# Two of sixteen attention jobs score in plain 32 bits, with a key tile of their own, in a two-layer cross-attention kernel

### What does this kernel compute?

```python
B, Q, S1, S2 = (4, 32, 256, 256)      # x is (4, 256, 256) here
D, H, K, F = (256, 16, 128, 1024)

def _cross_attention(q_in, kv_in, wq, bq, wk, bk, wv, bv, wo, bo, bias_k, bias_v):
    b, q_len, _ = q_in.shape
    t = kv_in.shape[1]
    qh = (q_in @ wq + bq).reshape(b, q_len, H, K)
    kh = (kv_in @ wk + bk).reshape(b, t, H, K)
    vh = (kv_in @ wv + bv).reshape(b, t, H, K)
    kh = jnp.concatenate([kh, jnp.broadcast_to(bias_k, (b, 1, H, K))], axis=1)
    vh = jnp.concatenate([vh, jnp.broadcast_to(bias_v, (b, 1, H, K))], axis=1)
    logits = jnp.einsum('bqhk,bthk->bhqt', qh, kh) / scale
    weights = jax.nn.softmax(logits, axis=-1)
    ctx = jnp.einsum('bhqt,bthk->bqhk', weights, vh).reshape(b, q_len, H * K)
    return ctx @ wo + bo

def _forward(...):
    x = x + _cross_attention(_layer_norm(x, ...), xf_1, ...)
    x = x + _cross_attention(_layer_norm(x, ...), xf_2, ...)
    h = _layer_norm(x, ...)
    return x + gelu(h @ w_fc1 + b_fc1) @ w_fc2 + b_fc2
...
```

### Which lines change?

Jobs 8 and 15 multiply plain float32 queries with plain float32 keys: one product of 257 columns a head in place of three passes of 258. Their queries go to Of (used before by the last output alone), and ScalarE writes them once; VectorE's low part is dropped. Their keys are copied by VectorE from PSUM to a new tile plain_keys, and ScalarE's high part is dropped. GpSimd copies the learned key's column to the same tile. The warm-up's zeros are 128 x 128 in that tile, in plain float32, instead of 128 x 512 in float32r of their own.

```diff
@@ -55,6 +55,7 @@
+PLAIN = (8, 15)
@@ -159,7 +160,8 @@
-        zeros, ones = sb("zeros", [P, 512], F32R), sb("ones", [1, Q])
+        plain_keys, ones = sb("plain_keys", [P, HG, T1]), sb("ones", [1, Q])
+        zeros = plain_keys[:, 0, 0:P]
@@ -250,6 +252,14 @@
+        def split_up_to(G):
+
+            return sum(g not in PLAIN for g in range(G + 1))
+
+        def queries_out(G):
+
+            return (q_hi, G + 1) if G in PLAIN else (q_lo, split_up_to(G))
+
@@ -393,7 +403,7 @@
-            pool.memset(zeros[:, :].bitcast(F32), 0.0).then_inc(zeroed, 1)
+            pool.memset(zeros, 0.0).then_inc(zeroed, 1)
@@ -435,6 +445,12 @@
+
+            def plain_learned_keys(G):
+
+                pool.wait_ge(scored, NG + 1 if G > NG else NG)
+                col1 = over_columns(lk[:, G * HG:(G + 1) * HG], HG, 1)
+                pool.tensor_copy(plain_keys[:, :, S:T1], col1).then_inc(lk_plain, 1)
@@ -504,6 +520,7 @@
             learned_keys(1)
+            plain_learned_keys(PLAIN[0])
             split_wkv(LATE_SPLITS[0])
             deviation(1)
@@ -513,6 +530,7 @@
                 if G == NG:
+                    plain_learned_keys(PLAIN[1])
                     grouped_keys()
@@ -565,6 +583,8 @@
             def key_hi(J):
+                if J in PLAIN:
+                    return
@@ -607,7 +627,7 @@
-                    ins = act.activation(Qh[G % 2][:, h, :], Qb[:, h * Q:(h + 1) * Q], ACT.Identity,
+                    ins = act.activation((Of if G in PLAIN else Qh[G % 2])[:, h, :], Qb[:, h * Q:(h + 1) * Q], ACT.Identity,
                                          bias=col(layer, g * HG + h))
@@ -797,12 +817,19 @@
             def key_lo(J):
-                dve.wait_ge(k_hi, J + 1)
                 i = J % RING * HG
+                if J in PLAIN:
+                    dve.wait_ge(k_done, J + 1)
+                    dve.wait_ge(scored, NG + 1 if J > NG else NG - 1)
+                    dve.tensor_copy(plain_keys[:, :, 0:S], Kb[:, :, :]).then_inc(k_lo, 1)
+                    return
+                dve.wait_ge(k_hi, split_up_to(J))
@@ -797,12 +817,19 @@
             def query_lo(G):
+                if G in PLAIN:
+                    return
@@ -1110,13 +1137,18 @@
             def scores(G):
-                pe.wait_ge(q_lo, G + 1)
+                pe.wait_ge(*queries_out(G))
                 pe.wait_ge(k_lo, G + 1)
                 pe.wait_ge(lk_ready, G // NG + 1)
+                if G in PLAIN:
+                    pe.wait_ge(lk_plain, PLAIN.index(G) + 1)
...
                 for h in range(HG):
+                    if G in PLAIN:
+                        ins = pe.matmul(Sb[h][:, 0:T1], Of[:, h, :], plain_keys[:, h, :], start=True, stop=True)
+                        continue
                     ins = three(Sb[h][:, 0:TP], [q[G % 2][:, h, :] for q in (Qh, Ql)],
                                 [k[:, G % RING * HG + h, :] for k in (keys_hi, keys_lo)], True, True)
@@ -1191,7 +1223,7 @@
             for _ in range(WARM):
-                pe.matmul(Sb[0][:, :], zeros[:, 0:P], zeros[:, :], start=True, stop=True)
+                pe.matmul(Sb[0][:, 0:P], zeros, zeros, start=True, stop=True)
```

More of the change, by code:

```diff
@@ L220, in build @@
         k_done, v_done, k_hi, k_lo, v_out = sem("k_done"), sem("v_done"), sem("k_hi"), sem("k_lo"), sem("v_out")
-        lk_hi = sem("lk_hi")
+        lk_hi, lk_plain = sem("lk_hi"), sem("lk_plain")
         ln_step, var_ready, rstd_step, rstd_ready = sem("ln_step"), sem("var_ready"), sem("rstd_step"), sem("rstd_ready")
@@ L1102, in query @@
                 if G >= 1:
-                    pe.wait_ge(q_lo, G)
+                    pe.wait_ge(*queries_out(G - 1))
                 for h in range(HG):
@@ L1140, in sum_values @@
                 if G == LAST:
-                    pe.wait_ge(q_lo, GROUPS)
+                    pe.wait_ge(*queries_out(LAST))
                 for h in range(HG):
@@ L1232, in _ @@
                 if G == NG - 1:
-                    pe.wait_ge(q_lo, NG)
+                    pe.wait_ge(*queries_out(NG - 1))
                     turn_x(1)
```

### What does the profiler show before the change?

The page is one execution under the profiler, slowest core; times in us unless marked ns, Lnnn a source line. Parts: engine busy times, 40 slices in busy tenths (PEclk is TensorE's granted clock), DMA queues, the critical chain, the costliest instruction groups (busy, mean ns, idle before and its releaser), DMA issues.

```text
span 155.9 us, 3643 instructions; the slowest of 8 cores (155.4 to 155.9 us)
## 1 busy us (share of the span) xinstructions
PE 147.7 (95%) x1248; PEld 136.9 (88%) x1248; DVE 104.1 (67%) x330; ACT 105.7 (68%) x280; POOL 88.6 (57%) x97
## 2 busy tenths in 40 slices
PE   6799999999999999999999999999999999699990
PEld 5489999999999989999999999999998998477650
DVE  0278878977858767475689877887733018999943
ACT  3146966786595968526594978677428857999950
POOL 4046655272552828956249575990006999999300
PEclk9999999999999999999999999999999999999998
DMA  5999999999783759971995343189200000000000
GB/s 146 218 294 326 342 335 344 321 344 229 244 271 118 289 183 267 275 249 26 197 310 139 117 139 105 37 211 282 111 4 0 0 0 2 2 4 0 4 0 34
DMA packets 8946, 25.42 MB, mean 163 GB/s; under 512 B 1120, under 2 KB 1376, under 8 KB 8672
## 3 DMA queue, kind: packets, MB, share of 16 engines
q1 hardware_dynamic: 8928, 25.19, 53.3%
HBM read 25.05 MB, written 0.13 MB: 162 GB/s over the span
## 4 chain that ended last, share of the span: by engine, by line
PE 79%; DVE 10%; DMA 4%; issue 3%; ACT 2%; SPq 1%; DVEq 0%; ACTq 0%
PE Ob L1145 9%; PE Qb L1108 9%; DVE wqo_ring L968 6%; PE Kb L1050 5%; PE Kb L1051 5%; PE Kb L1052 5%; PE PTb L1131 4%; PE Vb L1050 4%; PE Vb L1052 4%; PE Vb L1051 4%; DMA wkv_ring<-wkv_dram 4%; PE Sb L1050 3%; PE Sb L1051 2%; PE Sb L1052 2%; PE Wb L1050 2%
## 5 line engine op out<-in xcount | busy, mean ns | idle before, releaser
L425 POOL TENSOR_TENSOR wkvl<-wkv_ring,wkvh 128x1024 fp32r<-128x1024 f32 (+1 forms) x15 | 33.1, 2206 | 35.5 <-ACT wkvh L594 32.3
L631 ACT ACTIVATE prob<-Sb,nmax 128x257 f32<-128x257 f32 x32 | 15.0, 474 | 12.9 <-DVE nmax L784 12.9
L573 ACT ACTIVATE keys_hi<-Kb 128x512 fp32r<-128x512 f32 x16 | 9.7, 606 | 14.2 <-PE Kb L1052 11.6
L1050 PE MATMUL Vb<-wkvh,cTl 128*128 128x256 f32 x60 | 17.9, 299 | 0.0
L1050 PE MATMUL Kb<-cTh,wkvl 128*128 128x256 f32 x60 | 17.4, 290 | 0.0
L1145 PE MATMUL Ob<-PT,values 128*128 128x128 f32 x124 | 16.8, 278 | 0.4 <-ACT PT L639 0.3
L1108 PE MATMUL Qb<-hT,wqo_ring 128*128 128x128 f32 x128 | 16.9, 275 | 0.0
L1051 PE MATMUL Kb<-cTl,wkvh 128*128 128x256 f32 x60 | 16.9, 281 | 0.0
L1052 PE MATMUL Kb<-cTh,wkvh 128*128 128x256 f32 x60 | 16.8, 281 | 0.0
L1051 PE MATMUL Vb<-wkvl,cTh 128*128 128x256 f32 x60 | 16.8, 280 | 0.0
L1052 PE MATMUL Vb<-wkvh,cTh 128*128 128x256 f32 x60 | 16.8, 280 | 0.0
(11 more groups left out here) (213 smaller groups left out, 457.0 us busy)
## 6 DMA issues: line engine op xcount, KB each, us to landing
wkv_ring<-wkv_dram SPq DMA_DIRECT2D x12, 768.0 KB, 7.1
wqo_ring<-wq_dram SPq DMA_DIRECT2D x16, 256.0 KB, 6.5
wqo_ring<-wo_dram SPq DMA_DIRECT2D x16, 256.0 KB, 6.5
wkv_ring<-w_dram SPq DMA_DIRECT2D x2, 1024.0 KB, 9.5
wkv_ring<-wkv_dram SPq DMA_DIRECT2D x7, 256.0 KB, 7.8
wkv_ring<-wkv_dram SPq DMA_DIRECT2D x2, 512.0 KB, 8.1
rows<-rows_dram SPq DMA_DIRECT2D x1, 704.0 KB, 8.9
gw<-gw_dram SPq DMA_DIRECT2D x1, 640.0 KB, 7.5
```

Of the source, the lines that this page charges most:

```text
L425: pool.tensor_tensor(wkvl[i][:, part], wkv[J % RAW_KV][:, part], wkvh[i][:, part].bitcast(F32), ALU.subtract).then_inc(wkv_lo, 1)
L573: act.activation(keys_hi[:, i:i + HG, 0:S], Kb[:, :, :], ACT.Copy).then_inc(k_hi, 1)
L631: act.activation(prob[:, h, :], Sb[h][:, 0:T1], ACT.Exp, bias=nmax[:, h:h + 1], accum_out=sums[:, h:h + 1]).then_inc(exp_done, 1)
L1050: pe.matmul(out, w_lo, m_hi, start=first, stop=False)
```

### What were the times without the change?

| | |
|---|---|
| time, median of 3 runs | 157.75 us (157.59 to 158.05) |
| profiled execution, its own time | 157.81 us |
| its span, slowest core | 155.9 us |
| PE busy | 147.7 us (95%) |
| PEld busy | 136.9 us (88%) |
| DVE busy | 104.1 us (67%) |
| ACT busy | 105.7 us (68%) |
| POOL busy | 88.6 us (57%) |
| chain that ended last | PE 79%, DVE 10%, DMA 4%, issue 3%, ACT 2% |
| mean granted TensorE clock, per core | 0.994 to 1.000 |

### Faster or slower?

About level: a run takes 0.37% less time than it did.

| | before | after |
|---|---|---|
| time, median, runs side by side | 157.97 us | 157.36 us |
| ratio after to before | | 0.9963 (95%: 0.9956 to 0.9971) |
| profiled execution, its own time | 157.81 us | 157.56 us |
| mean of the eight cores' spans | 155.66 us | 155.25 us |
| PE busy | 147.7 us | 148.3 us |

The account below looks back on a forecast made before the run. The prediction took TensorE as the bound (busy 95% of the span): +0.3 us for dearer scores, -0.33 for job 8's dropped key split, -0.3 for the dropped query halves, sum -0.33 us; likeliest 157.4 us, range 157.0 to 158.0.

Parts of the forecast that it names:

- faster by over 0.3%: Whole kernel: outcome given chance 0.33, against 0.50 for within 0.3% and 0.17 for slower by over 0.3%.
- GpSimd's small copy: GpSimd's queue, ahead of the second layer's deviation: the copy may cost 0.1 us; not in the sum.
- The plain scores cost TensorE 0.14 us a job: Scores of jobs 8 and 15: two plain products take 0.86 us where six passes took 0.72; +0.3 us for both.
- The dropped split of job 8's keys gives 0.33 us: ScalarE's queue: the cast runs while keys are made, TensorE's loader loses its 0.48 us stall; 0.33 us kept.
- Job 8's scores about pay for themselves: Scores of job 8: their 0.16 us wait for the query's second half goes, about paying the longer scores.
- Job 15 about pays for itself: Turning at job 15: waited 0.19 us behind VectorE's queue, now 0.6 us lighter; about pays its own longer scores.
- The new warm-up is worth nothing: Kernel start: shorter memset starts warm-up earlier, but the first keys' second half waits for DMA until 6.59; worth 0.
- The feared slower start: Warm-up ends earlier or fills TensorE less, clock falls before 6.59, first products at half speed: about 1.6 us more, 159.3 us.

Follow-up runs that it names:

- job 8 alone: Changed kernel with only job 8 in plain 32 bits, job 15 in three passes as before, new warm-up kept; 157.61 us, ratio to before 0.9968.
- job 15 alone: Changed kernel with only job 15 in plain 32 bits, job 8 as before, new warm-up kept; 157.85 us, ratio to before 0.9978.

### Why was the prediction right, and where its steps were not?

The forecast was 157.4 us, 0.33 us under before, with half of the chance on a change within 0.3%. Measured were 157.36 us and a ratio of 0.9963 (0.9956 to 0.9971), which is 0.58 us: the direction and the main cause held, the size was short by some 0.25 us, and more weight should have lain on "faster by over 0.3%". The sum also left out the 0.1 us that the forecast had named for GpSimd's small copy.

The main cause of the gain is ScalarE's queue at job 6. It splits the keys of job 8 as soon as they are made, ahead of a weight cast and of the copy of the turned probabilities that TensorE needs next. With the split dropped, the stretch of TensorE from the turning of job 6's probabilities (their transposition) to the sums of job 7 over the values fell from 6.11 to 5.74 us. With an unused ScalarE operation of the same size put back in its place it was 6.15 us. That kernel took 157.98 beside 158.06 us before, a ratio of 0.9984 (0.9961 to 1.0008), too wide to show this by itself. The second cause is VectorE's queue at job 15, below.

- **The plain scores cost TensorE 0.14 us a job.** Right: two products of 257 columns took 0.87 us from start to start where the six passes took 0.72.
- **The dropped split of job 8's keys gives 0.33 us.** Right in its mechanism, and a little small: 0.37 us between first products, 0.43 between weight loads. What the forecast left unsaid is that VectorE had to be freed too. With three passes everywhere and the split only moved behind the copy, the same stall went, but VectorE waited 1.65 us for the split, with job 7's row maxima behind it; TensorE then waited 1.02 us for the normalizing, and the kernel was 0.42% slower than before.
- **Job 8's scores about pay for themselves, and GpSimd's small copy costs 0.1 us.** Right: 0.09 us lost between the turning of x for the second layer and the turning of job 8. Against the turning of x the first product of keys 11 came 0.16 us later (0.41 us before, 0.57 after), since it needs VectorE, VectorE's normalizing needs GpSimd, and GpSimd's queue holds the copy (0.19 us) ahead of it. With TensorE held back by the unused ScalarE operation it came 0.12 us later, and the whole stretch lost 0.05 us. So some 0.12 us go with the copy and 0.04 with TensorE being ahead. The copy was never taken out by itself; the chain is read from the traces. The rest of the stretch gained 0.07 us: a wait of some 0.22 us for the query's second half is gone, against 0.15 us for the dearer scores.
- **Job 15 about pays for itself, since VectorE gets lighter by the query's low half.** This is the step that failed. The stretch from the turning of job 14 to the sums of job 15 fell by 0.27 us (5.89 to 5.62), where 0.05 was forecast; between weight loads the gain is 0.23 us. The low half was not what carried it: given back alone, it left the stretch at 5.62 us (on the six cores that had full clock there). What the forecast did not see is that VectorE's operation on the keys of job 15, done in job 13, no longer waits for ScalarE's split, so that VectorE keeps a lead through job 14. With that wait and ScalarE's split given back the stretch was 5.74 us, with the low half given back as well 5.94 us. The second thing it missed is a wait that the profile does not mark: before, the weight load of job 14's sums came 0.18 us late, since VectorE's values were not ready. With VectorE as late as before and the dearer scores (0.14 us) kept, the stretch was 5.94 us against 5.89 before, so two thirds of the dearer scores fell into that wait; with VectorE early the wait is gone.
- **The new warm-up is worth nothing.** Right: with the old one the changed kernel took 157.40 us. TensorE starts its first key product 0.37 us later with it, and its first value product at the same time, since a DMA stands between. The feared slower start did not come with the new warm-up. Some cores do make the first key products at half speed, 0.43 us apart instead of 0.21: the first four on four of eight cores before and after, and on three with the old warm-up in the changed kernel. The granted clock reads 1.00 in the first 12 us all the same.
- **Not forecast:** 0.07 us lost between the turnings of jobs 8 and 14, present in each kernel whose job 15 is plain and in no other. On every core of these kernels the normalizing of job 10 took 0.97 to 1.00 us, in the others 0.84 to 0.87, and TensorE waited for it. GpSimd's second small copy moves its other copies against it. That this is the cause was only argued; the copy was not tried elsewhere.

Summed from the turning of job 6: -0.37 - 0.04 + 0.09 + 0.07 - 0.27 + 0.04 = -0.48 us, inside the timed 0.46 to 0.70 us. Kernels with job 8 alone (0.9968, 0.9944 to 0.9992) and job 15 alone (0.9978, 0.9957 to 1.0000) split it the same way, stretch by stretch.

### What carries over to other kernels?

Cost an operation that leaves a queue by what stands behind it there, and by who waits for its result on the other engines. Here 0.6 us of ScalarE work, off TensorE's path by its own result, held a copy that was on it, and dearer TensorE arithmetic paid for itself twice over because it freed two queues. Moving such work later only helps if its own reader is not in front of something urgent: here, with the split moved behind the copy, the kernel was 0.42% slower. Count small work on an idle-looking queue as well: a copy of 0.19 us on GpSimd came out again as 0.12 us on TensorE. To attribute a gain of a few tenths of a per cent, put back one dropped operation as unused work of the same size, and compare stretches between TensorE's landmarks over all cores; these repeated within 0.05 us around the jobs in question, where the timed intervals were up to 0.8 us wide. Check each stretch from weight load to weight load too, since a wait in front of a landmark moves the record of its first product.

### What did the runs show of the hardware?

A wait moves the record of the first product behind it, and a stretch that begins or ends there reads wrong by up to 0.1 us. Job 15 shows it (means of the cores). When TensorE comes to the turning of job 15's probabilities without a wait, as in the changed kernel, the first product starts 0.10 us behind its weight load and the second 0.11 us behind the first. When it has waited, as in the kernel before, the first is recorded together with its load and the second 0.17 us later.

From the first product of this turning to that of the sums the kernels took 1.30 us without a wait and 1.40 us with one. That looks like a price of 0.1 us for each wait, and there is none: from the second product of the turning to the weight load of the sums it is 1.18 us in all of them. With the key work of job 15 given back (ScalarE's split, and VectorE's wait for it) the normalizing ended 0.11 us later, counted from job 14's sums. The weight load of the turning came 0.11 us later too (0.13 instead of 0.03 us behind the last value product), the second product and the load of the sums 0.07 to 0.08 us later. Between first products the same delay reads as 0.02 us in front of the turning and 0.09 us behind it.

Job 15's stretch by first products, before and after, reads so: turn 14 to sums 14, with scores dearer by 0.14 us, 1.97 and 2.02 us; sums 14 to turn 15, with the marked wait of 0.19 us, 2.53 and 2.31; turn 15 to sums 15, 1.40 and 1.30. Of this last 0.10 us 0.06 lie at the turning, whose first product was recorded early before, and 0.04 at the sums, whose first product is recorded 0.05 us behind its load before and 0.02 after.
